# Ends of four attention stages: transposes into two PSUM places, the next layer's keys moved into the stage that follows, VectorE's normalised rows split around its last updates

## The chip, the cores and the metric

One core of a Trainium2 chip runs the whole program in one launch. The time is the device time in microseconds (us); before the change the median of three runs is 959.66 us (956.81 to 962.23).

## What is computed

Four decoder layers on x of 4 x 512 x 128 (2048 tokens of 128 numbers). Each layer is a cross attention on a context of 4 x 77 x 96, and then a mixture of experts with a router that picks two of eight experts for each token:

```python
x = x + L0_xattn(layernorm(x), ctx)      # 16 heads of 64
x = x + L0_ffn(layernorm(x))             # 8 experts, top 2, one shared expert
x = x + L1_xattn(layernorm(x), ctx)      # 8 heads of 128
x = x + L1_ffn(layernorm(x))             # capacity 512, rms norm, fallback
x = x + L2_xattn(layernorm(x), ctx)      # own norms inside and on its output, one null key
x = x + L2_ffn(layernorm(x))
x = x + L3_xattn(layernorm(x), ctx)      # 16 heads of 8, biases
x = x + L3_ffn(layernorm(x))             # capacity 640
```

All of it is in float32 (or in splits that keep its precision), and x stays on the chip in the tile X, as 16 tiles t of 128 tokens, four to a batch b.

## The kernel before, in words

There is no scheduler: for each engine the program lists its instructions in order, and engines wait for each other by semaphores. An engine that waits holds up all that stands behind it in its own list. PE is TensorE, DVE VectorE, ACT ScalarE, POOL GpSimd and SP the queue of DMAs.

**Attention of layer l.** The work comes in units: one tile t, and in layers 0, 2 and 3 one of two halves of heads (H = 2), in layer 1 all heads at once (H = 1). A unit's scores go by PE into PSUM banks 0 and 1 or 2 and 3 (L630, L636), DVE takes maximum and difference (L1642, L1653), ACT the exponential (L1130), DVE sum and reciprocal (L1659, L1670), and POOL multiplies by the reciprocal (`normalise`, L1388). The probabilities of the unit are then turned by PE: `transpose_p` writes four blocks into bank 4 and a fifth into bank 5 (L645, L650). ACT copies them to the tile PT in two copies (`p_out`, L1116 and L1118), and `project` multiplies PT by VW (L667) and adds both halves of a tile in one bank, 6 or 7 by turns. DVE adds the result to X (`begin_update`, L1676) and takes the row statistics (`end_update`, L1626). In layer 2 the result is normed first: ACT squares it (`o_square`, L1124), POOL takes a power (`o_pow`, L1393 and L1395), DVE scales it (L1680), and POOL adds it to X (`o_add`, L1400).

PE runs the scores of tile t beside the transposes and products of tile t - LAG (LAG is 2, in layer 1 it is 3). So after the last scores LAG tiles are left: four units in layers 0, 2 and 3, three in layer 1. This is the tail that the change is about:

```python
for t in range(T - lag, T):
    for hf in range(H):
        transpose_p(t, t % GROUP[l], hf, lambda: pe.wait_ge(xtb_ready, t0 + T))
        for j in keys_between(l, t, hf):
            keys(l + 1, j)
        project(t, t % GROUP[l], hf)
```

PT and bank 4 exist once, so each unit is turned, copied and multiplied before the next is turned. Between turning and multiplying, PE makes products for the next layer's keys (`keys`, L514, into banks 0 and 1 by turns), which ACT copies to KV (L1026, L1027): 8 in the tails of layers 0 and 1, one in that of layer 2. `project` of tile t also waits until the statistics of tile t - 2 are done (in layer 2: until tile t - 2 is scaled), because the bank is used again.

**Front.** Each normalised row block RW[t] is made by DVE (`front`, L1622) from X and a mean and a power of the variance. The chain for it is: statistics, `variances` on DVE (L1572 to L1596, in two parts, tiles 0 to 11 and 12 to 15), `powers` on POOL (L1333, in layer 1 a second one on L1335), and then the rows. PE turns the rows of a batch (L739), ACT copies them to XTA (L1181, L1183), and PE makes the router's logits of a batch (`gates`, L726). Before the last batch PE runs `fill`, products of a constant that keep it busy (L501): 6, 7, 11 and 3 in layers 0 to 3. DVE's router then reads the logits. In layer 0 the experts also wait for PE's `prep` of the next layer (L547, L553), which stands behind the gates in PE's list.

DVE's list at an attention's end is: last sum and reciprocal, variances of tiles 0 to 11, update of tile T - LAG - 1, the 12 row blocks 0 to 11, updates of the LAG last tiles, variances of tiles 12 to 15, their four row blocks.

Of the kernel before, what the change touches and what calls it, by code (L numbers as in the profile page):

```python
# [16 lines left out]
P = 128  # L17
B, S, D, CD, NK = 4, 512, 128, 96, 77
T = B * S // P
# [66 lines left out]
def fused_decoder_kernel(nc, x, ctxT, mask, consts, rows, aw, fw, ew, slots, made, out):  # L86
    with ExitStack() as ctx:
# [74 lines left out]
        PT = sb("PT", [P, 5, P])  # L162
# [180 lines left out]
        def keys_between(l, t, hf):  # L343

            if l == 3:
                return []
            n, i = LAG[l] * HALVES[l], (t - (T - LAG[l])) * HALVES[l] + hf
            return range(i * CHUNKS[l + 1] // n, (i + 1) * CHUNKS[l + 1] // n)
# [146 lines left out]
        def _(pe):  # L495
# [97 lines left out]
            def attention(l):  # L593
# [59 lines left out]
                def project(t, ph, hf):  # L653
# [8 lines left out]
                    for c in range(5):  # L662
# [4 lines left out]
                        op = mm(acc, PT[0:m, c, :], VW[0:m, batch_of(t), hf * 5 + c, :],  # L667
# [11 lines left out]
                def body(t, ph):  # L679
# [11 lines left out]
                    for hf in range(H):  # L691
# [13 lines left out]
                        project(t - lag, old, hf)  # L705
# [71 lines left out]
            def experts0():  # L777
# [28 lines left out]
                def down(t, par, g):  # L806
# [5 lines left out]
                    for k in range(3):  # L812
                        e = g * 3 + k
                        op = mm(PS[:, 6 + par, 0:D], PT[:, k, :], FA[:, F0["down"] + e * P:F0["down"] + (e + 1) * P],  # L814
                                start=(e == 0), stop=(e == EB - 1))
# [201 lines left out]
        def _(act):  # L1017
# [75 lines left out]
            def attention(l):  # L1093
# [20 lines left out]
                def p_out(t, hf):  # L1114
                    act.wait_ge(pt_ready, u0 + t * H + hf + 1)
                    A(PT[:, 0:4, :], PS[:, 4, :].rearrange("p (c n) -> p c n", n=P), ACT.Copy).then_inc(pte_ready, 1)  # L1116
                    m = rows_of(l, 4)
                    A(PT[0:m, 4, :], PS[0:m, 5, 0:P], ACT.Copy).then_inc(pte_last, 1)  # L1118
# [23 lines left out]
                def body(t, ph):  # L1142
                    nxt = (ph + 1) % 2
                    first = isinstance(t, int) and t == 0
                    for hf in range(H):
                        if not (isinstance(t, int) and t < lag):
                            p_out(t - lag, hf)
# [16 lines left out]
                for t in range(T - lag, T):  # L1164
                    for hf in range(H):
                        p_out(t, hf)
                        if l == 2 and hf == 0:
                            o_square(t - 1, (t - 1) % 2)
                        for j in keys_between(l, t, hf):
                            keys(l + 1, j)  # L1170
# [3 lines left out]
            def front(l):  # L1174
                if l == 3:
                    act.wait_ge(fw_in[3], 16)
                for b in range(B):
                    act.wait_ge(f_xt, B * l + b + 1)
# [20 lines left out]
            def experts0():  # L1199
# [10 lines left out]
                def ev(t, par, g):  # L1210
                    n = t * 3 + g
                    act.wait_ge(t_tr, n + 1)
                    A(PT[:, 0:3, :], PS[:, 4, 0:384].rearrange("p (c n) -> p c n", n=P), ACT.Copy).then_inc(t_ev, 1)
# [970 lines left out]
```

## Time and profile before

| | |
|---|---|
| median of 3 runs | 959.66 us (956.81 to 962.23) |
| the profiled execution's own time | 970.19 us |
| its span | 968.4 us |
| PE, weight load, DVE, ACT, POOL busy | 858.0, 680.6, 574.6, 448.4, 392.6 us |
| mean granted TensorE clock | 0.939 of full |

The busy times are sums over the whole span. A share of the span says little of what one stage waits for: for that the stretches of the timeline between an attention's last scores and the router's first instruction are to be read, four of them.

### The profile page before, as it was taken

How to read it: one execution, taken by the hardware profiler on the slowest of the kernel's cores; microseconds unless marked ns; L12 is line 12 of the kernel's file. 1: busy time of each engine (PE TensorE's matmuls, PEld its weight loads, DVE VectorE, ACT ScalarE, POOL GpSimd, SP SyncE). 2: the span in 40 equal slices, each digit the busy share in tenths (PEclk: the TensorE clock that was granted, in tenths of full speed). 3: DMA queues.
4: the chain of work that ended last, by engine and by line, in shares of the span. 5: the costliest groups of instructions: out<-in, count | busy, mean ns of one | idle time of the engine just before them, and what ended most of it. 6: DMA issues, size and time to landing. Idle time of an engine off the chain costs nothing.

```text
span 968.4 us, 17100 instructions
## 1 busy us (share of the span) xinstructions
PE 858.0 (89%) x5373; PEld 680.6 (70%) x5373; DVE 574.6 (59%) x1437; ACT 448.4 (46%) x1094; POOL 392.6 (41%) x412
## 2 busy tenths in 40 slices
PE   8899999999979986899969997899899984799990
PEld 5778886999867762456838776577667763499990
DVE  2298884555408948232189998434389887455544
ACT  5655555666535521523536664332456641144430
POOL 1444443111013443736635556320444440567751
PEclk9999999999989976699999999899999997799996
DMA  9700000000021000124240000000200005221115
GB/s 314 254 7 0 0 1 1 2 0 0 1 93 70 1 1 20 46 72 144 67 151 2 0 0 1 1 1 0 98 1 1 1 7 136 31 35 30 44 37 142
DMA packets 32506, 43.87 MB, mean 45 GB/s; under 512 B 3858, under 2 KB 24628, under 8 KB 31938
## 3 DMA queue, kind: packets, MB, share of 16 engines
q1 hardware_dynamic: 27842, 35.12, 11.4%
q0 software_dynamic: 4608, 8.02, 3.4%
q8 instruction: 33, 0.54, 0.2%
q14 instruction: 23, 0.19, 0.1%
HBM read 29.34 MB, written 15.25 MB: 46 GB/s over the span
## 4 chain that ended last, share of the span: by engine, by line
PE 58%; issue 12%; DVE 12%; POOL 8%; ACT 6%; DMA 3%; POOLq 0%; DVEq 0%; SPq 0%; ACTq 0%
PE PS L667 8%; PE PS L960 5%; PE PS L636 4%; PE PS L587 4%; PE PS L814 3%; POOL slots L1504 3%; PE PS L645 3%; POOL PR L1388 2%; PE PS L501 2%; PE PS L895 2%; PE PS L943 2%; PE PS L944 2%; PE PS L945 2%; PE PS L793 2%; PE PS L792 2%
## 5 line engine op out<-in xcount | busy, mean ns | idle before, releaser
L1388 POOL TENSOR_TENSOR PR<-PR,RI 128x616 f32<-128x616 f32 (+1 forms) x112 | 137.0, 1223 | 206.5 <-DVE RI L1670 206.5
L667 PE MATMUL PS<-VW,PT 128*128 128x128 f32 (+5 forms) x1120 | 153.5, 285 | 16.9 <-ACT PT L1116 8.1
L667 PEld LDWEIGHTS PS<-VW,PT 128*128 128x128 f32 (+2 forms) x1120 | 135.8, 194 | 38.1 <-issue 12.2
L1116 ACT ACTIVATE PT<-PS 128x512 f32<-128x512 f32 x112 | 66.8, 596 | 126.5 <-PE PS L650 126.5
L1642 DVE TENSOR_REDUCE MX<-PS 128x8 f32<-128x616 f32 (+1 forms) x112 | 88.8, 793 | 55.3 <-PE PS L636 45.9
L636 PE MATMUL PS<-G,XTB 128*128 (+3 forms) x320 | 100.7, 438 | 2.7 <-DVE PR L1653 2.7
L1130 ACT ACTIVATE PR<-PR 128x616 f32<-128x616 f32 (+1 forms) x112 | 81.1, 724 | 31.4 <-DVE PR L1653 24.8
L1659 DVE TENSOR_REDUCE RS<-PR 128x8 f32<-128x616 f32 (+1 forms) x112 | 88.7, 792 | 10.1 <-ACT PR L1130 6.3
L2026 DVE TENSOR_TENSOR HS<-PS,GS 128x384 f32<-128x384 f32 (+2 forms) x80 | 42.4, 530 | 86.1 <-ACT GS L1269 86.0
L636 PEld LDWEIGHTS PS<-G,XTB 128*128 128x128 f32 x320 | 55.8, 194 | 44.1 <-issue 42.8
L501 PE MATMUL PS<-FILL 128*128 128x512 bf16 x231 | 67.4, 440 | 9.2 <-DVE X L2048 4.9
L1928 DVE SCALAR_TENSOR_TENSOR HS<-PS,W,GS 128x128 f32<-128x128 f32 x144 | 41.6, 345 | 52.5 <-ACT GS L1206 52.5
L1269 ACT ACTIVATE GS<-PS 128x384 f32<-128x384 f32 (+2 forms) x80 | 37.6, 470 | 75.7 <-PE PS L945 52.3
L645 PE MATMUL PS<-CN,PR 128*128 128x128 f32 x448 | 68.0, 274 | 1.2 <-POOL PR L1388 1.2
L1653 DVE TENSOR_TENSOR PR<-PS,MX 128x616 f32<-128x616 f32 (+1 forms) x80 | 63.5, 793 | 0.1
L587 PE MATMUL PS<-AW,VB 128*128 128x128 f32 (+2 forms) x432 | 55.3, 285 | 4.7 <-ACT VB L1068 2.5
L1470 POOL DMA_INDIRECT XS<-slots,GID x40 | 42.6, 1066 | 38.6 <-DVE SID L1801 26.8
L587 PEld LDWEIGHTS PS<-AW,VB 128*128 128x128 f32 (+2 forms) x432 | 51.2, 194 | 8.0 <-ACT VB L1068 3.2
L1206 ACT ACTIVATE GS<-PS,S 128x128 f32<-128x128 f32 x144 | 42.3, 366 | 29.8 <-PE PS L794 29.8
L1333 POOL TENSOR_TENSOR SM<-SM,NH 128x12 f32<-128x12 f32 (+2 forms) x13 | 25.3, 1948 | 73.4 <-DVE SM L1592 43.0
L645 PEld LDWEIGHTS PS<-CN,PR 128*128 128x128 f32 x448 | 53.2, 142 | 2.3 <-POOL PR L1388 1.7
L501 PEld LDWEIGHTS PS<-FILL 128*128 128x128 bf16 x231 | 25.1, 115 | 38.8 <-issue 20.0
(263 smaller groups left out, 1846.3 us busy)
## 6 DMA issues: line engine op xcount, KB each, us to landing
made<-XS SPq DMA_DIRECT2D x2, 2048.0 KB, 20.2
AW<-in_aw SPq DMA_DIRECT2D x2, 2048.0 KB, 7.8
RW<-made SPq DMA_DIRECT2D x16, 256.0 KB, 5.0
WS<-in_ew SPq DMA_DIRECT2D x8, 384.0 KB, 3.2
WK<-in_ew SPq DMA_DIRECT2D x3, 768.0 KB, 5.7
WG<-in_ew SPq DMA_DIRECT2D x3, 768.0 KB, 9.7
slots<-XS SPq DMA_DIRECT2D x1, 2064.0 KB, 13.0
XS<-slots SPq DMA_DIRECT2D x8, 258.0 KB, 3.1
```

What stands on the lines that cost most here:

```text
L501: mm(PS[:, bank, :], FILL[:, 0:P], FILL[:, :], start=True, stop=True)
L587: op = mm(acc, lhs, AW[:, w0 + j * P:w0 + (j + 1) * P], start=(n == 0), stop=(n == len(ws) - 1 and not bias))
L636: op = mm(flat[:, a:z], lhs[:, par, :], g[:, a:z], start=True, stop=True)
L645: mm(PS[:, 4, c * P:(c + 1) * P], src[:, c * P:(c + 1) * P], ident, is_transpose=True, start=True, stop=True)
L667: op = mm(acc, PT[0:m, c, :], VW[0:m, batch_of(t), hf * 5 + c, :], start=(hf == 0 and c == 0), stop=end)
L960: op = mm(PS[:, 4 + (k * G + g) % 2, j * P:(j + 1) * P], HS[:, q, j * P:(j + 1) * P], w_down[:, (2 * H + c) * P:(2 * H + c + 1) * P], star ...
L1116: A(PT[:, 0:4, :], PS[:, 4, :].rearrange("p (c n) -> p c n", n=P), ACT.Copy).then_inc(pte_ready, 1)
L1130: A(p, p, ACT.Exp).then_inc(exp_ready, 1)
L1388: g.tensor_tensor(p, p, RI[:, q, :].unsqueeze(2).to_broadcast([P, 8, KEYS[l]]), ALU.mult).then_inc(prob_ready, 1)
L1642: v.tensor_reduce(mx, scored(q), AX.X, ALU.max).then_inc(max_ready, 1)
L1653: v.tensor_tensor(prview(l, ph * H + hf), scored(q), MX[:, q, :].unsqueeze(2).to_broadcast([P, 8, KEYS[l]]), ALU.subtract).then_inc(sub_re ...
L1659: v.tensor_reduce(RS[:, q, :], prview(l, ph * H + hf), AX.X, ALU.add).then_inc(sum_ready, 1)
```

## The change

Three things are edited, all in the ends of the attentions and in the fronts.

1. PE and ACT: PT gets two sides, and the units of the tail are turned into banks 4 and 5 and into banks 2 and 3 by turns. PE turns unit i + 1 before it multiplies unit i. The second unit waits until DVE has read the last scores, which are in banks 2 and 3.
2. The next layer's keys leave the tail: four stand before the first batch of the front and four before the second (layer 2: its one key before the second). The fills before the last batch are gone. Layer 3 has fills of 4 and 6 before the first two batches, layer 2 one of 10 before the third.
3. DVE: the 12 row blocks are split. In layers 0, 1 and 3 blocks 0 to 3 stand just before the last tile's update, blocks 4 to 15 behind the last variances. In layer 2 blocks 0 to 7 stand before the last two updates, 8 to 15 behind the last variances, and the update of tile 13 is begun before the variances; POOL takes its power of tile 13 before the last `normalise`.

```diff
-        PT = sb("PT", [P, 5, P])
+        PT = sb("PT", [P, 2, 5, P])
...
-        def keys_between(l, t, hf):
...
+        def keys_in_front(l, b):
+
+            if l == 3 or b > 1:
                 return []
...
+            n = CHUNKS[l + 1]
+            return range(b * (n // 2), n // 2) if b == 0 and n > 1 else range(n // 2, n) if b == 1 else []
...
-                for t in range(T - lag, T):
-                    for hf in range(H):
-                        transpose_p(t, t % GROUP[l], hf, lambda: pe.wait_ge(xtb_ready, t0 + T))
-                        for j in keys_between(l, t, hf):
-                            keys(l + 1, j)
-                        project(t, t % GROUP[l], hf)
+                units = [(t, hf) for t in range(T - lag, T) for hf in range(H)]
+
+                def turn_last(i):
+
+                    t, hf = units[i]
+                    u, bank_ = t * H + hf, 4 - 2 * (i % 2)
+                    pe.wait_ge(prob_ready, u0 + u + 1)
+                    if i % 2 == 0:
+                        pe.wait_ge(xtb_ready, t0 + T)
+                    if i == 1:
+                        pe.wait_ge(sub_ready, u0 + T * H)
+                    else:
+                        pe.wait_ge(pte_last, u0 + u - (1 if i else 0))
...
+                turn_last(0)
+                for i, (t, hf) in enumerate(units):
+                    if i + 1 < len(units):
+                        turn_last(i + 1)
+                    project(t, t % GROUP[l], hf, i % 2)
...
                 for b in range(B):
-                    if b == B - 1:
-                        fill({0: 6, 1: 7, 2: 11, 3: 3}[l], 2)
+                    for j in keys_in_front(l, b):
+                        keys(l + 1, j)
+                    if l == 3 and b < 2:
+                        fill((4, 6)[b], 2)
+                    if l == 2 and b == 2:
+                        fill(10, 2)
...
                     for hf in range(H):
+                        if l == 2 and last(t) and hf == H - 1:
+                            o_pow(T - lag - 1, (T - lag - 1) % 2)
                         normalise(t, ph, hf)
...
                 invert(T - 1, GROUP[l] - 1, H - 1)
+                if l == 2:
+                    begin_update(T - lag - 1, (T - lag - 1) % 2)
                 variances(2 * l + 1, 0)
                 if l == 2:
                     end_update(T - lag - 2, 0)
-                for t in range(T - lag - 1, T):
+                if l != 2:
+                    begin_update(T - lag - 1, (T - lag - 1) % 2)
+                end_update(T - lag - 1, (T - lag - 1) % 2)
+                if l == 2:
+                    front(l, 0, 2 * TPB)
+                for t in range(T - lag, T):
+                    if l != 2 and t == T - 1:
+                        front(l, 0, TPB)
                     begin_update(t, t % 2)
                     end_update(t, t % 2)
-                    if t == T - lag - 1:
-                        front(l, 0)
+                variances(2 * l + 1, 1)
+                front(l, 2 * TPB if l == 2 else TPB, T - TPB)
+                front(l, T - TPB, T)
```

PE's order at the end of layer 1's attention before: L645 and L650 turn a unit, L667 multiplies, L514 makes keys, L739 turns rows.

```order
L645 MATMUL PS<-CN,PR 128x128 x4
L650 MATMUL PS<-CN,PR 104x128
L514 MATMUL PS<-CTM,AW 128x308 x2
L667 MATMUL PS<-VW,PT 128x128 x5
L645 MATMUL PS<-CN,PR 128x128 x4
L650 MATMUL PS<-CN,PR 104x128
L514 MATMUL PS<-CTM,AW 128x308 x3
L667 MATMUL PS<-VW,PT 128x128 x5
L645 MATMUL PS<-CN,PR 128x128 x4
L650 MATMUL PS<-CN,PR 104x128
L514 MATMUL PS<-CTM,AW 128x308 x3
L667 MATMUL PS<-VW,PT 128x128 x5
```

Each unit's products for the keys stand between its transposes and its products with VW. The same place now; L727 and L730 are the transposes of `turn_last`, L763 turns rows.

```order
L727 MATMUL PS<-CN,PR 128x128 x4
L730 MATMUL PS<-CN,PR 104x128
L727 MATMUL PS<-CN,PR 128x128 x4
L730 MATMUL PS<-CN,PR 104x128
L667 MATMUL PS<-VW,PT 128x128 x5
L727 MATMUL PS<-CN,PR 128x128 x4
L730 MATMUL PS<-CN,PR 104x128
L667 MATMUL PS<-VW,PT 128x128 x10
L514 MATMUL PS<-CTM,AW 128x308 x4
L763 MATMUL PS<-CN,RW 128x128 x4
L514 MATMUL PS<-CTM,AW 128x308 x4
L763 MATMUL PS<-CN,RW 128x128 x4
```

The keys moved from between transposes and products to behind the last product, and each unit is now turned one product ahead.

DVE at the same place before, from the update of tile 12 (L1676, L1626) on; L1622 makes row blocks.

```order
L1676 TENSOR_TENSOR X<-X,PS 128x128
L1626 BN_STATS ST<-X 128x6
L1622 TENSOR_SCALAR RW<-X,SM 128x128 x12
L1676 TENSOR_TENSOR X<-X,PS 128x128
L1626 BN_STATS ST<-X 128x6
L1676 TENSOR_TENSOR X<-X,PS 128x128
L1626 BN_STATS ST<-X 128x6
L1676 TENSOR_TENSOR X<-X,PS 128x128
```

The twelve row blocks stand behind the first of the four updates. And now (L1704, L1654 and L1650 are the same three).

```order
L1704 TENSOR_TENSOR X<-X,PS 128x128
L1654 BN_STATS ST<-X 128x6
L1704 TENSOR_TENSOR X<-X,PS 128x128
L1654 BN_STATS ST<-X 128x6
L1704 TENSOR_TENSOR X<-X,PS 128x128
L1654 BN_STATS ST<-X 128x6
L1650 TENSOR_SCALAR RW<-X,SM 128x128 x4
L1704 TENSOR_TENSOR X<-X,PS 128x128
L1654 BN_STATS ST<-X 128x6
```

Four row blocks instead of twelve stand among the updates, and they stand before the last update alone.

POOL at the end of layer 2's attention before: L1388 is `normalise`, L1393 and L1395 `o_pow`, L1400 `o_add`, L1333 `powers`.

```order
L1400 TENSOR_TENSOR X<-X,OT 128x128
L1388 TENSOR_TENSOR PR<-PR,RI 128x624 x2
L1400 TENSOR_TENSOR X<-X,OT 128x128
L1333 TENSOR_TENSOR SM<-SM,NH 128x12
L1393 TENSOR_TENSOR OE<-OV,EPS 128x1
L1395 TENSOR_TENSOR OR<-OE,NH 128x1
L1400 TENSOR_TENSOR X<-X,OT 128x128
L1393 TENSOR_TENSOR OE<-OV,EPS 128x1
```

The powers of the first twelve tiles stand ahead of the power of tile 13. And now (L1413, L1418, L1420, L1425 and L1358 in the same roles).

```order
L1425 TENSOR_TENSOR X<-X,OT 128x128
L1413 TENSOR_TENSOR PR<-PR,RI 128x624
L1418 TENSOR_TENSOR OE<-OV,EPS 128x1
L1420 TENSOR_TENSOR OR<-OE,NH 128x1
L1413 TENSOR_TENSOR PR<-PR,RI 128x624
L1425 TENSOR_TENSOR X<-X,OT 128x128 x2
L1358 TENSOR_TENSOR SM<-SM,NH 128x12
L1418 TENSOR_TENSOR OE<-OV,EPS 128x1
L1420 TENSOR_TENSOR OR<-OE,NH 128x1
L1425 TENSOR_TENSOR X<-X,OT 128x128
```

The power and the addition of tile 13 moved ahead of the powers of the first twelve tiles, and its power ahead of the last `normalise`.

## Rows read from the trace of the kernel before

**Rows 1.** The page's chain that ended last, shares of the span by engine
```profile
PE 58%; issue 12%; DVE 12%; POOL 8%; ACT 6%; DMA 3%; POOLq 0%; DVEq 0%; SPq 0%; ACTq 0%
```

**Rows 2.** Timeline of PE, layer 0's end: start us, us, engine line op out<-in xcount [idle before]
```profile
132.58 0.60 PE L645 MATMUL PS<-CN,PR 128*128 128x128 f32 x4
...
135.23 1.35 PE L667 MATMUL PS<-VW,PT 128*128 128x128 f32 x10 [0.90 <-ACT PT L1116]
...
144.53 1.04 PE L739 MATMUL PS<-CN,RW 128*128 128x128 f32 x8
...
148.02 1.46 PE L501 MATMUL PS<-FILL 128*128 128x512 bf16 x6
...
150.99 0.95 PE L726 MATMUL PS<-FA,XTA 128*128 128x8 f32 x8
151.80 5.27 PE L547 MATMUL PS<-KV,AW 128*128 128x308 f32 x16
```

**Rows 3.** Timeline of DVE, layer 0's end
```profile
140.47 3.17 DVE L1622 TENSOR_SCALAR RW<-X,SM 128x128 f32<-128x128 f32 x12 [1.87 <-POOL SM L1333]
...
148.07 1.11 DVE L1622 TENSOR_SCALAR RW<-X,SM 128x128 f32<-128x128 f32 x4 [1.12 <-POOL SM L1333]
```

**Rows 4.** Timeline of PE, layer 1's end
```profile
335.73 0.60 PE L645 MATMUL PS<-CN,PR 128*128 128x128 f32 x4
...
338.10 1.35 PE L667 MATMUL PS<-VW,PT 128*128 128x128 f32 x10 [0.62 <-ACT PT L1116]
...
339.84 2.12 PE L514 MATMUL PS<-CTM,AW 96*128 96x308 f32 x6
...
347.29 1.59 PE L667 MATMUL PS<-VW,PT 128*128 128x128 f32 x10 [1.66 <-DVE ST L1626]
...
359.71 0.95 PE L726 MATMUL PS<-FB,XTA 128*128 128x8 f32 x8
```

**Rows 5.** Timeline of DVE, layer 1's end
```profile
341.07 0.28 DVE L1676 TENSOR_TENSOR X<-X,PS 128x128 f32<-128x128 f32 x1
341.39 0.29 DVE L1626 BATCH_NORM_STATS2 ST<-X 128x6 f32<-128x128 f32 x1
343.54 3.17 DVE L1622 TENSOR_SCALAR RW<-X,SM 128x128 f32<-128x128 f32 x12 [1.86 <-POOL SM L1333]
...
360.70 0.39 DVE L1572 TENSOR_TENSOR SM<-SM 128x16 f32<-128x16 f32 x2 [7.13 <-PE PS L726]
```

**Rows 6.** Timeline of POOL, layer 1's end
```profile
338.62 1.26 POOL L1388 TENSOR_TENSOR PR<-PR,RI 128x616 f32<-128x616 f32 x1 [0.49 <-DVE RI L1670]
```

**Rows 7.** The page's costliest groups: ACT's copy of the transposes
```profile
L1116 ACT ACTIVATE PT<-PS 128x512 f32<-128x512 f32 x112 | 66.8, 596 | 126.5 <-PE PS L650 126.5
```

**Rows 8.** Timeline of PE, layer 2's end
```profile
594.38 1.35 PE L667 MATMUL PS<-VW,PT 128*128 128x128 f32 x10 [1.98 <-ACT PT L1116]
...
601.46 2.51 PE L667 MATMUL PS<-VW,PT 128*128 128x128 f32 x10 [2.56 <-DVE OT L1680]
...
616.30 0.95 PE L726 MATMUL PS<-FA,XTA 128*128 128x8 f32 x8
```

**Rows 9.** Timeline of POOL, layer 2's end
```profile
597.90 2.29 POOL L1333 TENSOR_TENSOR SM<-SM,NH 128x12 f32<-128x12 f32 x1 [0.94 <-DVE SM L1592]
```

**Rows 10.** Timeline of DVE, layer 2's end
```profile
609.43 0.35 DVE L1680 SCALAR_TENSOR_TENSOR OT<-PS,OR,CN 128x128 f32<-128x128 f32 x1 [2.97 <-POOL OR L1395]
...
613.40 1.12 DVE L1622 TENSOR_SCALAR RW<-X,SM 128x128 f32<-128x128 f32 x4 [1.14 <-POOL SM L1333]
```

**Rows 11.** Timeline of PE, layer 3's end
```profile
790.90 1.35 PE L667 MATMUL PS<-VW,PT 128*128 128x128 f32 x10 [1.74 <-ACT PT L1116]
...
806.65 0.95 PE L726 MATMUL PS<-FC,XTA 128*128 128x8 f32 x8
```

**Rows 12.** Windows of layer 1's end: us, busy time of each engine, PEclk, DMA share, GB/s
```profile
344.20:347.60 3.40, 1.60 (x6) 0.63 (x6) 3.33 (x14) 1.40 (x5) 1.60 (x1) 1.00 0.00 0
347.60:351.00 3.40, 3.40 (x21) 3.17 (x19) 1.92 (x11) 0.97 (x2) 0.00 (x0) 0.60 0.00 0
```

More of the change, by code:

```diff
@@ L704, in body @@
                         scores(t, ph, hf)
-                        project(t - lag, old, hf)
+                        project(t - lag, old, hf, 0)
                 if l == 3:
@@ L711, in attention @@
                     in_groups(pe, l, body)
-                for t in range(T - lag, T):
-                    for hf in range(H):
-                        transpose_p(t, t % GROUP[l], hf, lambda: pe.wait_ge(xtb_ready, t0 + T))
-                        for j in keys_between(l, t, hf):
-                            keys(l + 1, j)
-                        project(t, t % GROUP[l], hf)
+                units = [(t, hf) for t in range(T - lag, T) for hf in range(H)]
[9 more added lines that the diff above has]
+                        pe.wait_ge(pte_last, u0 + u - (1 if i else 0))
+                    src = PR[:, (t % GROUP[l]) * H + hf, :]
+                    for c in range(4):
+                        mm(PS[:, bank_, c * P:(c + 1) * P], src[:, c * P:(c + 1) * P], ident, is_transpose=True,
+                           start=True, stop=True)
+                    m = rows_of(l, 4)
+                    mm(PS[0:m, bank_ + 1, 0:P], src[:, 4 * P:4 * P + m], ident, is_transpose=True,
+                       start=True, stop=True).then_inc(pt_ready, 1)
+                turn_last(0)
[3 more added lines that the diff above has]
+                    project(t, t % GROUP[l], hf, i % 2)
             def front(l):
@@ L1165, in attention @@
                     for hf in range(H):
-                        p_out(t, hf)
+                        p_out(t, hf, ((t - (T - lag)) * H + hf) % 2)
                         if l == 2 and hf == 0:
                             o_square(t - 1, (t - 1) % 2)
-                        for j in keys_between(l, t, hf):
-                            keys(l + 1, j)
                 if l == 2:
@@ L1177, in front @@
                 for b in range(B):
+                    for j in keys_in_front(l, b):
+                        keys(l + 1, j)
                     act.wait_ge(f_xt, B * l + b + 1)
@@ L1212, in ev @@
                     act.wait_ge(t_tr, n + 1)
-                    A(PT[:, 0:3, :], PS[:, 4, 0:384].rearrange("p (c n) -> p c n", n=P), ACT.Copy).then_inc(t_ev, 1)
+                    A(PT[:, 0, 0:3, :], PS[:, 4, 0:384].rearrange("p (c n) -> p c n", n=P), ACT.Copy).then_inc(t_ev, 1)
                 load_kind(ACT.Silu)
@@ L1612, in deviations, with front @@
                 shifts(l, 0)
-            def front(l, part):
+            def front(l, a, z):
                 stage = 2 * l + 1
-                a, z = PARTS[stage][part]
+                part = 0 if z <= T - TPB else 1
                 dve.wait_ge(pow_ready, PART0[stage] + part + 1)
-                if l == 2 and part == 0:
+                if l == 2 and a == 0:
                     dve.wait_ge(x_acc, 2 * T)
@@ L2078, in _ @@
                 attention(l)
-                variances(2 * l + 1, 1)
-                front(l, 1)
                 router(l)
```

21 lines of the change are left out of this document (10 added, 11 removed).

## The prediction, made before the changed kernel was run

> **What bounds the kernel now.** I read the page's chain first: most of the way to the end runs over PE, and a good part of the rest over DVE and POOL [rows 1]. No busy share tells what an attention's end is worth, so I then read the timelines of the four stretches from the last scores to the router's first instruction. The reader is to see in them three kinds of loss.
>
> First, PE idles between turning a unit and multiplying it, while ACT copies: 0.90 us ahead of layer 0's first product [rows 2], 0.62 in layer 1 [rows 4], 1.98 in layer 2 [rows 8] and 1.74 in layer 3 [rows 11]. The copies hold PE up although each is short, 0.6 us by the mean [rows 7], since PT and bank 4 exist once.
>
> Second, in layer 1 DVE makes twelve row blocks in 3.17 us from 343.54 [rows 5], and the update of tile 13 stands behind them. PE's product of tile 15 waits for that tile's statistics and starts only at 347.29, after 1.66 us of idleness [rows 4]. In layer 2 the same order holds the scaling of tile 13, and the product that waits for it starts at 601.46 after 2.56 us [rows 8].
>
> Third, behind the layer 1 idleness TensorE's granted clock falls: it is 1.00 in 344.2 to 347.6, where PE is busy 1.60 us of 3.40, and 0.60 in the next stretch, where PE is never idle [rows 12]. Full is the 2.4 GHz level and half is 1.2 GHz. Layer 2's product behind its idleness takes 2.51 us where others take 1.35 [rows 8].
>
> The ends that count are the last gates. DVE's router starts at 360.70, at once when layer 1's last gates (from 359.71, 0.95 us) are done [rows 4, 5]. In layers 2 and 3 they start at 616.30 and 806.65 [rows 8, 11]. In layer 0 PE goes on from its gates to the next layer's matrices at 151.80 [rows 2]; the experts wait for those, so there PE's own list decides.
>
> **Costs of the pieces.** Turning a unit takes 0.6 us [rows 2]. A product takes 1.35 with its drain, and the next may start after about 1.1, an estimate. A key: three took 2.12 us, ACT's copy of the first included, so 0.7 each [rows 4]; I take that since it is the same pair of banks. Its low end is PE's own pace, an estimate of 0.52; its high end is one full round of product and copy, an estimate of 1.05. Turning a batch's rows takes 0.5 (two batches in 1.04), a batch's gates 0.8 (150.99 to 151.80), two fills 0.45 (six took 1.46) [rows 2]. Four row blocks take 1.05 (3.17 for twelve), and from the end of the last product (144.53) to the start of the last four row blocks pass 3.5 us (148.07) [rows 2, 3]. PE's list from the last product to the last gates is now 8 keys 5.6, rows 2.0, gates 3.2, fills 0.45: 11.3 us.
>
> **Layer 0.** The first product still starts at about 135.2, since ACT's last exponential is ahead of its copy. From there four products and two turnings follow without a gap: 135.2 + 4.4 + 1.2 = 140.8 instead of 144.53. DVE's row blocks 0 to 3 are made from about 140.5, when POOL's powers are there [rows 3], and end at 141.5, hidden. But then the 8 keys come, which before filled the waits: 140.8 + 11.3 = 152.1, against 151.80. The six fills that went were 1.46 us. The 3.7 us won in the tail are paid back to the keys. I enter 0, with ends of -1.5 (keys at 0.52) and +3 (keys at 1.05).
>
> **Layer 1.** PE turns tile 14 before it multiplies tile 13, and POOL's probabilities of tile 14 come about 338.1, so product 13 moves from 338.10 to some 338.7. Tile 15's probabilities are there at 339.88 [rows 6], which is in time. Product 14 waits for the statistics of tile 12, done at 341.7 (341.39 + 0.29) [rows 5]. Tile 13's update follows at once, as no row blocks are ahead of it: its statistics are done at 342.3, and product 15 is held up by nothing. The last product ends at 341.7 + 2.2 = 343.9, not 348.6. The row blocks 0 to 3 come at 343.54 to 344.6 and delay the last update by 0.7. PE's 11.3 us end at 355.2 against 360.7. The last row blocks come at about 350, ahead of PE's need at 352.8. **-5.5 us**, at the full clock throughout. About 4 of these are the half clock that goes with its cause, and the rest is the wait behind the twelve row blocks.
>
> **Layer 2.** Products start at 594.4 as before and end at 594.4 + 4.4 + 1.2 = 600.0 instead of about 608. They decide nothing then. POOL's power of tile 13 ahead of the last `normalise` waits for ACT's square and moves that by 0.5; the powers of twelve tiles start some 1.1 us later than at 597.90 [rows 9], behind DVE's new scaling ahead of its variances and two additions on POOL, and end at 601.3. Row blocks 0 to 7 end at 603.4. Two updates follow. From the start of the last one to the last four row blocks passed 4.0 us (609.43 to 613.40) [rows 10]; the first of the two takes 1.7, an estimate for scaling, addition, and the next tile's power. So the last four row blocks start at 603.4 + 1.7 + 4.0 = 609.1, 4.3 us earlier. PE idles from 600.0 to 602.4, which may halve its clock; its ten fills then take up to twice their 2.2 us, which costs some 0.5 at the end. **-3.7 us**, with ends -5 and +1 (half the clock to the last gates).
>
> **Layer 3.** It has no keys. The first product stays at 790.9 [rows 11], the last ends at about 796.7 instead of 799.9, since the third waits for tile 13's statistics until 794.5. Then DVE decides: row blocks 0 to 3 until 797.4, the 3.5 us to the last variances' powers, and 1.0 more, since blocks 4 to 11 outlast POOL's power. The last four blocks start at 801.9 instead of 803.7. The new fills, 4 and 6, stand in PE's idle time. **-1.5 us**, with ends -2.5 and 0.
>
> **Sum.** 0 - 5.5 - 3.7 - 1.5 = -10.7 us. Against the profiled execution's 970.19 (span 968.4 and 1.8 around it) this gives 959.5. That execution was 10.5 us above the median of the runs shown, so the forecast for the median is 959.66 - 10.7 = **949.0 us**.
>
> **The second place weighed.** The rows show PE idle for ACT's copies in the tails of all four layers [rows 2, 4, 8, 11], so I give the two places the 3.7 us of layer 0 (which pay for its keys) and most of layer 3. The Trainium skill, TensorE: Matmul & The Clock Gate, section HAM oscillation, tells of a matmul kernel in which adding PSUM double-buffering gave no further gain. By that the sum would be that of the second rival below. No rows before show the two places at work.
>
> **Rivals.**
> 1. *The clock falls in layer 1 all the same.* PE now pauses about 1.9 us for tile 14's probabilities and 1.3 for tile 12's statistics, where keys stood before. If half the clock is then granted for 10 us as it was, the 11.3 us grow by some 4.5. For it: it fell there before, behind one pause of 1.66 us [rows 4, 12]. Against: the two new pauses are split by a product, and layer 3's tail pauses 1.74 us [rows 11] with no product behind it slowed. Sum -6.2: 953.5 us. Chance 0.20.
> 2. *The second place is worth nothing*, as copies and waits still come one by one. Each tail then keeps one unit in flight at about 2.4 us: layer 0 +2.5, layer 1 -4.3, layer 3 0, layer 2 unchanged, as its rows are late anyway. Sum -5.5: 954.2 us. Chance 0.12.
> 3. *Keys at a full round each*, 1.05 us: +2.8 in layers 0 and 1. Sum -5.1: 954.6 us. Chance 0.12.
> 4. *Slower: PE loses its clock in the fronts*, layer 0's above all, since the fills went and keys paced by ACT leave it partly idle. It decides once layer 0's whole front runs at half: 11.3 us become some 19, +8; with layer 1 at +2, layer 2 at +1 and layer 3 at 0 the sum is +11: 970.7 us. Against: while keys were made in the tail of layer 0 no product slowed. Chance 0.04.
> 5. *It does nothing*, because what follows the gates has another bound. Rows 5 speak against: DVE waits 7.13 us for the last gates. 959.7 us. Chance 0.02.
>
> **Numbers.** The forecast has a chance of 0.50. A measurement of this kernel can tell about 0.5% from no change, 4.8 us, so faster means below 954.9. Of each case's chance I count as faster nearly all for the forecast, three quarters for rival 1, and somewhat over half for rivals 2 and 3: faster 0.77, same 0.19, slower 0.04. The range takes in the low ends together (-15) and the first three rivals with their spread: 944 to 956.5 us.
>
> **What would show it.** Right: products back to back in layer 0's tail, and no gain at its last gates; in layer 1 the last product ends some 8.2 us after the first turning of the tail (343.9 against 335.73), no row blocks stand between the updates of tiles 12 and 14, the clock is full and the last gates come 5 us earlier; in layer 2 PE idles ahead of the first rows, and the last four row blocks come 4 us earlier. Wrong: keys at 1 us each, half a clock behind the last products of layers 0 or 1, or last row blocks there that PE waits for.

## The result, and the profile after

| | before | the change |
|---|---|---|
| median of the runs compared | 960.58 us (20 runs, 956.81 to 967.83) | 955.43 us (20 runs, 950.88 to 963.08) |
| ratio | | 0.9943 (95%: 0.9923 to 0.9963) |
| profiled execution, own time; span | 970.19; 968.4 us | 963.08; 961.3 us |
| mean granted clock in it | 0.939 | 0.931 |

The change makes the kernel 0.57% faster, about 5.5 us (3.6 to 7.4). The forecast was 10.7. The sign is right and 955.43 lies in the forecast's range, but the size is off by half.

The chain of waits is split among the engines as before [rows 1]:

```profile
PE 58%; DVE 12%; issue 12%; POOL 8%; ACT 6%; DMA 2%; POOLq 0%; DVEq 0%; SPq 0%; ACTq 0%
```

Timeline of PE at layer 0's end, after (L667 multiplies, L514 makes keys, L746 is the gates, L547 `prep`):

```profile
135.23 1.35 PE L667 MATMUL PS<-VW,PT 128*128 128x128 f32 x10 [0.50 <-ACT PT L1141]
...
138.65 2.50 PE L667 MATMUL PS<-VW,PT 128*128 128x128 f32 x20
140.99 2.57 PE L514 MATMUL PS<-CT,AW 96*128 96x308 f32 x8
...
150.60 1.72 PE L746 MATMUL PS<-FA,XTA 128*128 128x8 f32 x8
152.17 4.46 PE L547 MATMUL PS<-KV,AW 128*128 128x308 f32 x8
```

The first product starts where it did [rows 2], and the four run without a gap until 141.15 (forecast 140.8). The last gates take 1.72 us where a batch took 0.95 before: their clock is half. `prep` starts at 152.17 (forecast 152.1), against 151.80.

Timeline of PE at layer 1's end, then of DVE there (L1704 updates X, L1650 makes row blocks, L1600 at 354.84 is the router):

```profile
339.13 1.28 PE L667 MATMUL PS<-VW,PT 128*128 128x128 f32 x10
...
342.08 2.50 PE L667 MATMUL PS<-VW,PT 128*128 128x128 f32 x20 [1.03 <-DVE ST L1654]
344.42 2.56 PE L514 MATMUL PS<-CTM,AW 96*128 96x308 f32 x8
...
353.85 0.95 PE L746 MATMUL PS<-FB,XTA 128*128 128x8 f32 x8
```

```profile
341.94 0.27 DVE L1704 TENSOR_TENSOR X<-X,PS 128x128 f32<-128x128 f32 x1
...
344.03 1.10 DVE L1650 TENSOR_SCALAR RW<-X,SM 128x128 f32<-128x128 f32 x4
...
354.84 0.38 DVE L1600 TENSOR_TENSOR SM<-SM 128x16 f32<-128x16 f32 x2 [3.20 <-PE PS L746]
```

No row blocks stand between the updates of tiles 12 and 14, the last product ends at 344.6 (forecast 343.9), and the router follows the last gates at 354.84 (forecast 355.2, before 360.70 [rows 5]).

Timeline of PE at layer 2's end, then of DVE there:

```profile
591.30 2.40 PE L667 MATMUL PS<-VW,PT 128*128 128x128 f32 x20
595.98 0.63 PE L763 MATMUL PS<-CN,RW 128*128 128x128 f32 x4 [2.28 <-DVE RW L1650]
...
599.00 4.43 PE L501 MATMUL PS<-FILL 128*128 128x512 bf16 x10
...
606.66 0.95 PE L746 MATMUL PS<-FA,XTA 128*128 128x8 f32 x8
```

```profile
598.51 0.35 DVE L1708 SCALAR_TENSOR_TENSOR OT<-PS,OR,CN 128x128 f32<-128x128 f32 x1 [0.53 <-POOL OR L1420]
...
601.24 2.37 DVE L1650 TENSOR_SCALAR RW<-X,SM 128x128 f32<-128x128 f32 x8
```

PE idles 2.28 us before the first rows (forecast 600.0 to 602.4), and ten fills take 4.43 us where the forecast had 2.2 for them at full clock, so they run at half. From the last scaling to the last four of these blocks, which start at 602.49, 4.0 us pass, as before [rows 10]. Counted from the last scores, DVE starts these four blocks after 19.5 us instead of 23.9: 4.4 us earlier, forecast 4.3.

Timeline of PE at layer 3's end, then the windows of it (us, busy time of each engine, PEclk, DMA share, GB/s):

```profile
786.47 2.50 PE L667 MATMUL PS<-VW,PT 128*128 128x128 f32 x20
...
792.79 0.66 PE L763 MATMUL PS<-CN,RW 128*128 128x128 f32 x4 [1.23 <-DVE RW L1650]
...
798.69 1.72 PE L746 MATMUL PS<-FC,XTA 128*128 128x8 f32 x8
```

```profile
790.00:794.00 4.00, 2.77 (x21) 1.80 (x20) 3.73 (x19) 1.29 (x2) 1.04 (x1) 1.00 0.31 88
794.00:797.00 3.00, 3.00 (x23) 3.00 (x23) 0.78 (x4) 1.48 (x3) 0.00 (x0) 0.72 0.69 161
797.00:800.50 3.50, 3.50 (x16) 3.00 (x17) 0.06 (x1) 0.34 (x1) 0.00 (x0) 0.50 0.83 232
```

Here is a new loss. PE is idle for 1.23 of the 4 us from 790, its clock is still full there, and then it falls to half, which lasts until past the last gates.

**Where the time went.** Call an end the time from the start of an attention's last scores on PE to the end of its last gates. In us, one profiled execution each:

| end of layer | 0 | 1 | 2 | 3 | sum |
|---|---|---|---|---|---|
| before, the execution shown above | 21.6 | 27.4 | 27.8 | 21.1 | 97.9 |
| forecast for the change | 21.6 | 21.9 | 24.1 | 19.6 | 87.2 |
| the change | 21.9 | 21.2 | 24.6 | 22.0 | 89.7 |

The ends of the change came within 2.5 us of the forecast in sum, nearly all of it in layer 3. By these rows it should have gained 8.1 us, and it gained 5.5.

### The profile page after: what moved, and what is told of

Read it like the earlier page. It is cut to its first block, busy times and chain, and to the rows that moved or that the text cites. A ratio compares the mean times of both kernels' runs of the same rounds, so it can differ in the third digit from the quotient of the medians.

```text
span 961.3 us, 17069 instructions
## 1 busy us (share of the span) xinstructions
PE 859.4 (89%) x5366; PEld 678.8 (71%) x5366; DVE 575.7 (60%) x1437; ACT 448.6 (47%) x1094; POOL 391.5 (41%) x412
## 3 DMA queue, kind: packets, MB, share of 16 engines
q1 hardware_dynamic: 27842, 35.12, 11.4%
## 4 chain that ended last, share of the span: by engine, by line
PE 58%; DVE 12%; issue 12%; POOL 8%; ACT 6%; DMA 2%; POOLq 0%; DVEq 0%; SPq 0%; ACTq 0%
PE PS L667 7%; PE PS L984 5%; PE PS L636 4%; PE PS L587 3%; PE PS L838 3%; POOL slots L1532 3%; PE PS L501 3%; POOL PR L1413 3%; PE PS L645 2%; PE PS L919 2%; PE PS L967 2%; PE PS L968 2%; PE PS L969 2%; PE PS L817 2%; PE PS L816 2%
## 5 line engine op out<-in xcount | busy, mean ns | idle before, releaser
L1413 POOL TENSOR_TENSOR PR<-PR,RI 128x616 f32<-128x616 f32 (+1 forms) x112 | 136.8, 1221 | 206.6 <-DVE RI L1698 206.6
L667 PE MATMUL PS<-VW,PT 128*128 128x128 f32 (+5 forms) x1120 | 150.2, 282 | 7.1 <-DVE ST L1654 2.3
L667 PEld LDWEIGHTS PS<-VW,PT 128*128 128x128 f32 (+2 forms) x1120 | 133.3, 192 | 25.2 <-DVE ST L1654 9.0
L1141 ACT ACTIVATE PT<-PS 128x512 f32<-128x512 f32 x112 | 66.8, 596 | 114.5 <-PE PS L650 107.2
L501 PE MATMUL PS<-FILL 128*128 128x512 bf16 x224 | 72.0, 475 | 8.7 <-DVE X L2086 4.4
L645 PE MATMUL PS<-CN,PR 128*128 128x128 f32 x388 | 58.5, 273 | 1.2 <-POOL PR L1413 1.2
L1231 ACT ACTIVATE GS<-PS,S 128x128 f32<-128x128 f32 x144 | 42.2, 365 | 29.8 <-PE PS L818 29.8
L1515 POOL DMA_INDIRECT made<-YS,SID x40 | 41.9, 1048 | 24.3 <-ACT YS L1305 14.6
L1358 POOL TENSOR_TENSOR SM<-SM,NH 128x12 f32<-128x12 f32 (+2 forms) x13 | 25.4, 1956 | 63.1 <-DVE SM L1620 40.2
```

Of the source, the lines that this page charges most:

```text
L501: mm(PS[:, bank, :], FILL[:, 0:P], FILL[:, :], start=True, stop=True)
L645: mm(PS[:, 4, c * P:(c + 1) * P], src[:, c * P:(c + 1) * P], ident, is_transpose=True, start=True, stop=True)
L667: op = mm(acc, PT[0:m, side, c, :], VW[0:m, batch_of(t), hf * 5 + c, :], start=(hf == 0 and c == 0), stop=end)
L1141: A(PT[:, side, 0:4, :], PS[:, bank_, :].rearrange("p (c n) -> p c n", n=P), ACT.Copy).then_inc(pte_ready, 1)
L1413: g.tensor_tensor(p, p, RI[:, q, :].unsqueeze(2).to_broadcast([P, 8, KEYS[l]]), ALU.mult).then_inc(prob_ready, 1)
```

## The experiments

Each ratio is to the kernel before, run beside it on the same chip. Four of the runs repeat a kernel without an edit: three profile the kernel before again, one the change.

**The kernel before, profiled again**, no edit.

> The kernel before, unchanged, for a second profile. Theory (the lost clock behind layer 1's last product belongs to the kernel before): the last gates of layer 1 end some 27.4 us after its last scores again, with TensorE's granted clock at half for about 10 us behind the last product. Rival (that half clock was chance, so 4 us of the gain at layer 1 were in the profile and not in the median): the clock stays full there and the stretch is about 23 us long. Either way the stretches of layers 0, 2 and 3 are 21.6, 27.8 and 21.1 us.

> The kernel before once more, for a third profile of its four ends (last scores to last gates). In the profile of the prediction they took 21.6, 27.4, 27.8 and 21.1 us, in the second 21.6, 24.1, 25.3 and 21.1. Theory (the first had two chance stretches of half clock): 24 to 25 and 25 to 26 in layers 1 and 2 again. Rival (the second was the lucky one): 27 in both.

> The same as the run before it, for a fourth profile: how often the ends of layers 1 and 2 fall to half clock in the kernel before. Theory: one of them in half of the executions, for 3 to 5 us of time. Rival: never or always.

| end of layer | 0 | 1 | 2 | 3 | sum | own time |
|---|---|---|---|---|---|---|
| first execution | 21.6 | 27.4 | 27.8 | 21.1 | 97.9 | 970.19 |
| second | 21.6 | 24.1 | 25.3 | 21.1 | 92.1 | 959.64 |
| third | 21.6 | 22.9 | 25.3 | 21.1 | 90.9 | 958.21 |
| fourth | 21.6 | 24.1 | 25.3 | 21.1 | 92.1 | 957.67 |

Timeline of PE in the third execution, at layer 1's end and layer 2's:

```profile
344.77 1.38 PE L667 MATMUL PS<-VW,PT 128*128 128x128 f32 x10 [1.66 <-DVE ST L1626]
...
594.18 1.38 PE L667 MATMUL PS<-VW,PT 128*128 128x128 f32 x10 [2.56 <-DVE OT L1680]
```

And its window from the first of these products to the end of layer 1's gates:

```profile
344.77:353.60 8.83, 8.58 (x67) 7.27 (x67) 3.63 (x17) 2.28 (x4) 4.29 (x6) 1.00 0.00 0
```

The waits are the same to 0.01 us, 1.66 and 2.56. But the products behind them take 1.38 us and not 1.59 and 2.51 [rows 4, 8], and the clock stays at 1.00 where it was 0.60 [rows 12]. So the half clock behind those waits was no fixed part of the kernel before. In layer 1 it came in three executions of four: in the first for nearly the whole front (7 fills took 3.15 us), in the second and fourth for a shorter time (the product took 1.96 and 1.99 us, the fills 1.46 for six and 1.67 for seven, which is full clock), in the third not at all. In layer 2 it came in the first alone; in the three others the product took 1.38.

The first execution's layer 2 also moved the rows that decide. Counted from the last scores, its last four row blocks started after 23.9 us, and in the three others after 21.5.

**The change again**, no edit.

> The changed kernel, unchanged, timed again with a second profile, as the base of the three kernels with more fills. Theory (the change is worth about 2.5 us at equal clocks by the stretches of the second profile of before, more only against the first): ratio to before between 0.992 and 0.998, and in the profile the ends (last scores to last gates) take 21 to 25 us in layers 0 to 3, some half clock in the fronts of layers 0, 2 or 3. Rival (the forecast's 10.7 us are there and the profile was unlucky): ratio near 0.989.

955.87 us, 0.9939 (0.9912 to 0.9966). Ends 21.1, 21.2, 24.6, 23.2: 90.1 us. Layers 1 and 2 repeat to the tenth, and layer 3's half clock is there again. So against the second and fourth executions of before the ends gain 2.0 to 2.4 us, against the third 0.8 to 1.2, and against the mean of all four (93.2) 3.3 by the mean of these two (89.9).

Layer 1's end is the one that the change made steady. In all nine profiled executions here that have the three edits in layer 1, that end had the full clock throughout, and it took 21.2 us (22.4 in the two that have more fills there). In three of four of before the clock fell in it.

**One edit alone, and pairs.** Two places alone: keys, fills and the order of DVE and POOL as before.

```diff
-                    for j in keys_in_front(l, b):
-                        keys(l + 1, j)
-                    if l == 3 and b < 2:
-                        fill((4, 6)[b], 2)
-                    if l == 2 and b == 2:
-                        fill(10, 2)
+                    if b == B - 1:
+                        fill({0: 6, 1: 7, 2: 11, 3: 3}[l], 2)
...
-                    if l != 2 and t == T - 1:
-                        front(l, 0, TPB)
+                    if t == T - lag - 1:
+                        front(l, 0, T - TPB)
```

> The kernel before with edit 1 alone: two places for the transposes, keys still in the tail, VectorE's order as before. Theory: the tail of layer 0 ends some 2 us earlier as each unit's copies are covered, layers 1 and 2 win nearly nothing since their last products wait for VectorE behind its twelve row blocks, layer 3 at most 1: sum -2 to -3 us. Rival (a second place is worth nothing): within 1 us of before.

The order of DVE and POOL alone (edit 3), in the kernel before:

```diff
-                    if t == T - lag - 1:
-                        front(l, 0)
+                    if l != 2 and t == T - 1:
+                        front(l, 0, TPB)
...
+                variances(2 * l + 1, 1)
+                front(l, 2 * TPB if l == 2 else TPB, T - TPB)
+                front(l, T - TPB, T)
```

> The kernel before with edit 3 alone: VectorE's and POOL's order as in the change, one place for the transposes, keys in the tail, fills as before. Theory: layer 1 -3 to -6 us (no wait behind twelve row blocks, clock full), layer 2 -3, layers 0 and 3 within 1: sum -6 to -9. Rival (the order alone only moves the wait to the copies): sum -3 or less.

The keys and fills alone (edit 2), in the kernel before:

```diff
-                        for j in keys_between(l, t, hf):
-                            keys(l + 1, j)
...
+                    for j in keys_in_front(l, b):
+                        keys(l + 1, j)
```

> The kernel before with edit 2 alone: the keys in front of the first two batches, fills as in the change. Theory: the keys no longer fill the tail's waits but cost 0.65 us each behind it: layers 0 and 1 lose 2 to 5 us each, and the clock falls in at least one of these fronts: slower by 4 to 8 us. Rival (keys stand in time that PE waits for rows anyway): within 2 us of before.

Keys and order in one place, that is the change without edit 1:

```diff
-                turn_last(0)
-                for i, (t, hf) in enumerate(units):
-                    if i + 1 < len(units):
-                        turn_last(i + 1)
-                    project(t, t % GROUP[l], hf, i % 2)
+                for t in range(T - lag, T):
+                    for hf in range(H):
+                        transpose_p(t, t % GROUP[l], hf, lambda: pe.wait_ge(xtb_ready, t0 + T))
+                        project(t, t % GROUP[l], hf, 0)
```

> The change without edit 1: one place for the transposes, keys in the front, VectorE's order as in the change. Theory (the second place is worth the tail's waits, since nothing else fills them when the keys are gone): 3 to 6 us above the change, tails of layers 0 and 3 at 13 to 14 us instead of 10.7. Rival (as the order alone did badly only for want of keys in front, two edits suffice): within 1.5 us of the change.

Places and order, with keys and fills where they were, that is the change without edit 2:

```diff
+                    for j in keys_between(l, t, hf):
+                        keys(l + 1, j)
                     project(t, t % GROUP[l], hf, i % 2)
...
-                    for j in keys_in_front(l, b):
-                        keys(l + 1, j)
```

> The change without edit 2: two places, VectorE's order as in the change, but the keys in the tail and the old fills. Theory (the order puts row blocks 4 to 15 behind the last variances, and only the keys in front cover that): fronts of layers 0 and 1 wait for rows and fall to half clock as with the order alone, 10 us or more above the change. Rival (the keys' place does not matter): within 2 us of the change.

| edits | median us | ratio (95%) | ends 0, 1, 2, 3 | sum |
|---|---|---|---|---|
| places | 961.12 | 0.9989 (0.9957 to 1.0021) | 21.3, 22.9, 25.8, 23.1 | 93.2 |
| order | 980.88 | 1.0205 (1.0137 to 1.0272) | 30.0, 27.1, 31.1, 26.4 | 114.5 |
| keys | 966.55 | 1.0059 (1.0021 to 1.0097) | 29.6, 28.1, 27.8, 21.3 | 106.8 |
| keys + order | 961.49 | 1.0030 (0.9998 to 1.0061) | 24.3, 22.8, 26.0, 22.5 | 95.6 |
| places + order | 983.57 | 1.0260 (1.0201 to 1.0319) | 29.8, 27.8, 29.5, 24.1 | 111.2 |
| all three | 955.43 | 0.9943 (0.9923 to 0.9963) | 21.9, 21.2, 24.6, 22.0 | 89.7 |

No edit is shown to gain alone. The places make no difference that can be told, the keys lose 0.6%, and the order loses 2%, where a gain of 6 to 9 us was expected. Of the two pairs tried, places with order loses 2.6%, and keys with order cannot be told from no change. Places with keys was not tried, so what the order is worth beside these two has no run of its own. Timeline of PE with the order alone, layer 0 (L746 turns rows, L733 is the gates):

```profile
142.45 0.60 PE L746 MATMUL PS<-CN,RW 128*128 128x128 f32 x4
145.94 1.12 PE L746 MATMUL PS<-CN,RW 128*128 128x128 f32 x4 [2.89 <-DVE RW L1633]
146.85 1.72 PE L733 MATMUL PS<-FA,XTA 128*128 128x8 f32 x8
```

Its window from there to the end of the last gates:

```profile
145.94:158.17 12.23, 12.00 (x51) 10.29 (x53) 1.99 (x8) 1.79 (x3) 6.00 (x10) 0.50 0.00 0
```

The order puts row blocks 4 to 15 behind the last variances. The second batch's rows are late by 2.89 us, and the front behind runs at half: from the end of the last product to the end of the last gates 15.7 us pass, where 7.2 passed before. In the change keys stand ahead of the first batch's rows and of the second's, and PE never waits for those rows. What the keys buy in layers 0 and 1 is not their own time but this cover.

The keys alone open pauses in the tail, as they stood between turning and multiplying. Timeline of PE with the keys alone, layer 0's tail, and then with keys and order, the same place:

```profile
135.23 1.35 PE L667 MATMUL PS<-VW,PT 128*128 128x128 f32 x10 [1.94 <-ACT PT L1119]
...
138.09 2.50 PE L667 MATMUL PS<-VW,PT 128*128 128x128 f32 x10 [0.69 <-ACT PT L1119]
...
142.43 2.48 PE L667 MATMUL PS<-VW,PT 128*128 128x128 f32 x10 [0.78 <-ACT PT L1119]
```

```profile
132.98 1.35 PE L667 MATMUL PS<-VW,PT 128*128 128x128 f32 x10 [1.94 <-ACT PT L1119]
135.57 1.38 PE L667 MATMUL PS<-VW,PT 128*128 128x128 f32 x10 [0.69 <-ACT PT L1119]
138.27 1.35 PE L667 MATMUL PS<-VW,PT 128*128 128x128 f32 x10 [0.78 <-ACT PT L1119]
```

The pauses are the same (1.94, 0.69, 0.78). With the keys alone the products behind them take 2.5 us, with keys and order 1.38. The two kernels differ in DVE's order and each was profiled once, so that the clock fell by chance in the one is likely, but not shown. The Trainium skill, TensorE: Matmul & The Clock Gate, section A second HAM failure mode: psum-queue depth-cycling, tells of a kernel whose short and frequent pauses between groups of matmuls made the clock swing. The first of these executions agrees: it has half the clock behind pauses of 1.94 and 0.69 us, and the second has the same pauses at full clock.

The second place closes these pauses: products 2 to 4 then follow each other. The kernel with keys and order has a ratio of 1.0030 and the change 0.9943, so beside the other two edits the place is worth 0.9% (0.5 to 1.2 if the two errors are taken as independent), and 95.6 - 89.7 = 5.9 us of the profiled ends. The Trainium skill, TensorE: Matmul & The Clock Gate, section HAM oscillation, tells of a kernel in which PSUM double-buffering gave no further gain. The places alone agree with it here (0.9989, 0.9957 to 1.0021); beside the other two edits the measurement is another.

**More fills.** One fill behind each key in layers 0 and 1:

```diff
                         keys(l + 1, j)
+                        if l < 2:
+                            fill(1, 2)
```

> The change with one fill product behind each of the eight keys in the fronts of layers 0 and 1, where TensorE waits for ScalarE's copies. Theory (layer 0's front and the matrices after it ran partly at half clock since the six fills went): full clock there, 2 to 3 us less than the change. Rival (the fall has nothing to do with those fills): the fills cost time, 0 to 2 us more than the change.

957.91 us, 0.9970 (0.9936 to 1.0003). It was expected to be 2 to 3 us below the change, and it cannot be told from it. From the end of the last product to the end of the last gates layers 0 and 1 take 11.4 us, where they take 10.2 at full clock without these fills, and the matrices behind layer 0's gates then ran at 1.00 in 149.09 to 156.20. In the change `prep`'s stretch 152.17 to 159.30 had 0.66. So there is a cost and a saving, and no net gain is shown.

Fills in front of rows that DVE makes late:

```diff
                     if l == 3 and b < 2:
-                        fill((4, 6)[b], 2)
-                    if l == 2 and b == 2:
-                        fill(10, 2)
+                        fill((6, 11)[b], 2)
+                    if l == 2 and b in (0, 2):
+                        fill((9, 16)[b // 2], 2)
```

> The change with more fills where TensorE waits for row blocks: 6 and 11 in layer 3 instead of 4 and 6, 9 ahead of the first batch of layer 2 and 16 instead of 10 ahead of its third. Theory (idleness ahead of row blocks brings half the clock in the fronts of layers 2 and 3): layer 3's end 19.5 us instead of 22, layer 2's 23.5 instead of 24.6: 2 to 4 us less than the change. Rival: no change, or up to 2 us more, if the fills run at half clock and delay the rows' transposes.

> The change with more fills at the rows once more, on the same chip as the two others, so that layer 3 stands alone between it and layers 0, 1 and 2. Theory: ratio to before 0.990 to 0.993 again; layer 3 within 1 us of nothing. Rival: its first result was a chance of the clock, ratio 0.994 as the change.

954.23 us, 0.9910 (0.9882 to 0.9938); the second time, 952.36, 0.9913 (0.9883 to 0.9944). Timeline of PE at layer 3's end, the second time:

```profile
782.98 1.46 PE L501 MATMUL PS<-FILL 128*128 128x512 bf16 x6
...
784.71 2.54 PE L501 MATMUL PS<-FILL 128*128 128x512 bf16 x11
787.08 0.60 PE L765 MATMUL PS<-CN,RW 128*128 128x128 f32 x4
...
791.33 0.95 PE L746 MATMUL PS<-FC,XTA 128*128 128x8 f32 x8
```

The pause of 1.23 us is gone, and a batch's gates take 0.95 instead of 1.72. The end is 19.7 us (20.8 the first time) against 22.0 and 23.2. Layer 2's is 23.4 both times, against 24.6.

Both kinds of fill:

> The change with the added fills of both. Theory: the sum of both, 4 to 6 us less than the change, 950 us or less. Rival: within 1 us of the change.

956.52 us, 0.9957 (0.9934 to 0.9980), where 4 to 6 us below the change were expected: the fills behind the keys take back part of what the others give.

**The change in some layers only.** In the other layers all is as before. Where layers 2 and 3 are changed, they have the fills of 9 and 16 and of 6 and 11.

```diff
+NEW = (1, 2)
...
+                if l not in NEW:
+                    for t, hf in units:
+                        transpose_p(t, t % GROUP[l], hf, lambda: pe.wait_ge(xtb_ready, t0 + T))
+                        for j in keys_between(l, t, hf):
+                            keys(l + 1, j)
+                        project(t, t % GROUP[l], hf, 0)
+                    return
```

> The change in layers 1 and 2 alone, with layer 2's fills of 9 and 16; the ends of layers 0 and 3 as before. Theory (layers 0 and 3 give nothing back: layer 0 pays its keys behind the tail and its half clock in the matrices that follow, layer 3 pays with half clock): 1 to 3 us less than the change with more fills at rows, near 952, and fewer microseconds at half clock than the change. Rival (layers 0 and 3 bring part of the measured 5 us): 2 us or more above it.

> The same with layer 0's end changed as well, so that layer 0 stands alone between this run and the one before it. Theory: layer 0 costs 0 to 2 us, all of it behind its last gates, where the next layer's matrices run partly at half clock. Rival: it gains 1 us or more, as its tail is 3.5 us shorter.

> The change with more fills at the rows, in layers 1, 2 and 3; the end of layer 0 as before. Theory (layer 0's end gives 0.6 us at full clock and takes 1 to 2 back in the matrices behind it, at half clock): ratio to before 0.989 to 0.992, 0 to 1.5 us less than with layer 0 changed too, and 133.1 to 133.6 us from layer 0's last gates to layer 1's first scores. Rival (layer 0's change is worth its 0.6 us or more): 1 us above it, ratio 0.992 to 0.994.

| layers changed | median us | ratio (95%) | ends 0, 1, 2, 3 |
|---|---|---|---|
| 1, 2 | 955.54 | 0.9956 (0.9937 to 0.9975) | 21.6, 21.2, 23.4, 21.1 |
| 0, 1, 2 | 956.98 | 0.9961 (0.9939 to 0.9983) | 22.0, 21.2, 23.4, 21.1 |
| 1, 2, 3 | 952.12 | 0.9904 (0.9874 to 0.9933) | 21.6, 21.2, 24.6, 19.7 |
| all, same fills | 952.36 | 0.9913 (0.9883 to 0.9944) | 21.0, 21.2, 23.4, 19.7 |

Layer 0's part makes no difference that these runs can tell. Layers 1 and 2 together give 0.44%, and layer 3 gives some 0.5% on top once its fills are longer; its end, 1.4 us shorter, shows less than half of that, and where the rest comes from stays open. That differs from the expectation, which gave layer 3 nothing. The last two kernels are 0.3 to 0.4% below the change as given, about the size of the errors; the two runs of the kernel with longer fills together (0.9910 and 0.9913) are just clear of them. Between the last two nothing can be told. In the third row layer 2's end is 24.6 with the same fills, at a mean clock of 0.95: the longer fills do not always hold the clock.

## Why the prediction was right or wrong

**Right: the mechanics.** Last products, last gates and DVE's blocks came within 0.7 us of the forecast times in layers 0 and 1. The table of ends shows it: 21.9, 21.2 and 24.6 against 21.6, 21.9 and 24.1. DVE's sums held in layers 2 and 3 too: the last four row blocks started 4.4 and 2.0 us earlier, forecast 4.3 and 1.8. A key cost less than the 0.7 us I took: four start at 140.99 and the rows behind them at 143.39, which makes 0.6. Rival 3 (1.05 us each) is refuted.

**Wrong: the step from the profiled execution to the median.** The prediction took -5.5 and -3.7 us out of ends of 27.4 and 27.8, and then subtracted the sum from the median, though that execution was 10.5 us above it. It said "about 4 of these are the half clock that goes with its cause". The cause, the pause of 1.66 us, was there in all four executions, and the full 10 us of half clock in one. Layer 2's term names no clock, but it counts from the scaling at 609.43, which stood behind the product of 2.51 us: against the three other executions the same row blocks came 2.0 us earlier and not 4.4. Against these three layer 1's end is shorter by 1.7 to 2.9 us and layer 2's by 0.7. The terms were right for that execution and too large for the median. The surplus over the median was known, and it should have been looked for in the very ends that were priced.

**Wrong: layer 3, -1.5 forecast, +0.9 and +2.1 measured.** The order of work came as forecast, but "The new fills, 4 and 6, stand in PE's idle time" left 1.23 us of idleness behind them, and the clock fell after it, in both executions. So the term left out the clock on the strength of fills that ended too soon. With fills that reach to the rows and the clock full throughout, the end is 19.7 us, 1.4 shorter than before and what was forecast (19.6); in the other execution with these fills the clock fell at the last gates, and it was 20.8.

**Right, but with a part unseen: layer 0, forecast 0.** The end measured +0.4 and -0.4. At full clock it is 21.0, that is -0.6, since keys are cheaper. But in the change the clock falls in the last gates or in `prep`: from the last gates to layer 1's first scores 135.0 and 135.9 us passed. Over the five profiled executions with the change's layer 0 it was 133.7 to 135.9, mean 134.9, and over the six with layer 0 as before 133.1 to 134.7, mean 133.5. The two overlap, so a loss of some 1.4 us here is likely and not shown.

**The rivals.** 1: the clock did not fall behind layer 1's two pauses (1.73 and 1.03 us), in any of nine executions. 2: the second place is worth 0.9% beside the other edits, and nothing that can be told without them. 4: its mechanism, clock lost in fronts where fills went or end too soon, is there in layers 0 and 3. Against the executions at full clock it costs some 3 us in layer 0, `prep` included, and 2.3 and 3.5 in layer 3, not 20 in all. Its full force shows where the keys do not cover the rows: order alone, +2.05%. 5: the ratio of 0.9943 is clear of 1.

**Left open.** The ends of the profiled executions explain 3.3 us of the measured 5.5 by their means, and anything from 0.8 to 8.1 by single pairs. Outside the ends the profiled executions show no gain: there the four of before took 863.8 to 870.5 us and the two of the change 867.4 and 871.5. These two were also slower than their kernel's median, 963.08 and 959.34 us against 955.43. Every run has a mean granted clock, too. Over the runs of the change it averages 0.943 and over those of before 0.947, though the change is faster. A straight line through each kernel's runs, read at the same clock of 0.9477, gives 961.0 us before and 954.1 after, an estimate of 6.8 us. That is near the 5.6 between the third execution of before and the second with longer fills, both at full clock in all four ends (90.9 and 85.3). The change then gives some 1 to 2 us back to a lower clock elsewhere. The same line for the kernel with longer fills gives 954.6 at that clock, no less than the change, while its own clock averages 0.950: by this estimate what those fills give is all clock. In which stretches the average run of before loses what its profiles did not show was not settled, as the runs without a profile have no stretches.

## What to carry to other kernels

Before an idle time or a half clock is priced as a gain, look at it in more than one execution. A profiled execution that lies 1% above the median carries losses that the median does not have, and they can lie in the place that looks most worth mending. Of the 12.0 us of span between the first and the third execution of before, 7.0 lay in the four ends.

A reorder that takes work out of a gap must say what covers the gap afterwards. Here three edits of which none was shown to gain alone made 0.57% together: the order makes rows late and the keys cover that, and the keys leave pauses in the tail that the second place closes. Longer fills at the pauses that were left, in layers 2 and 3, brought some 0.3% more.

## What the runs showed of the hardware

- One program with the same pauses to 0.01 us is granted the full clock in one execution and the half in another: in four executions of the kernel before a product took 1.59, 1.96, 1.38 and 1.99 us behind 1.66 us of idleness, and 2.51, 1.38, 1.38 and 1.38 behind 2.56 us. In these four the longer pause cost the clock less often.
- The executions of the change spread by over 1% (950.9 to 963.1 us), and with them their mean granted clock (0.931 to 0.953). In the change 0.01 of mean clock goes with some 4.6 us (30 runs), in the kernel before with some 7.2 (98 runs).
- A fall of the clock follows the pause late: in layer 3 the 4 us that hold the pause have 1.00, the next windows 0.72 and 0.50, with PE busy all along.
